# Graph attention inside a four-layer kernel: queries move from the free axis to the partitions, and part of the probabilities is turned by DMA

### Which function is being tuned?

```python
def _L1_gnn_ref(node_matrix, adjacency_matrix, Wks, Wqs, Wvs, Wo):
    ...
    adj = jnp.maximum(adjacency_matrix, eye)
    q = jnp.einsum('nd,hdk->hnk', node_matrix, Wqs)
    k = jnp.einsum('nd,hdk->hnk', node_matrix, Wks)
    v = jnp.einsum('nd,hdk->hnk', node_matrix, Wvs)
    scores = jnp.einsum('hqk,hmk->hqm', q, k) * kd ** (-0.5)
    scores = scores + IDENTITY_BIAS * eye - MASK_VAL * (1.0 - adj)
    att = jax.nn.softmax(scores, axis=-1)
    return jnp.einsum('hqm,hmk,hko->qo', att, v, Wo)
...
x = x + _L1_gnn_ref(_layernorm(x, axis=-1), adj, L1_gnn_Wks, L1_gnn_Wqs, L1_gnn_Wvs, L1_gnn_Wo)
```

### What was edited?

The scores are computed once, with 128 queries on the partitions and the 2048 keys of a head in four PSUM banks. One row step is one head and 128 queries; there are 128 steps. VectorE adds the mask, writes the masked scores to SBUF as f32 and takes their maximum, 1024 keys in one instruction; ScalarE takes one exponential over 2048 keys, with the row sum. The probabilities then have their queries on the partitions and have to be turned. Ten of the 16 key blocks are split into f16 parts first (ScalarE eight blocks and GpSimd two for the high part, GpSimd all ten for the low part) and turned by DMA; six are turned as f32 by TensorE and split from PSUM by ScalarE and VectorE. Products with the values follow three steps behind, as 48 matmuls of 64 columns per step. The early maxima are gone, and the value projections move into the first three steps.

```diff
-        EARLY = 2
+        STEPS = H * NT
         LAG = 3
-        SHIFT = 7
-        ROW_AT = SHIFT + 2
+        V_AHEAD = (0, NT - 6, NT - 3, NT)
...
+            def turn_high_part(t):
...
+                if t >= LAG:
+                    sp.wait_ge(heads_psum, t - LAG + 1)
+                sp.wait_ge(row_cast, t + 1)
+                sp.wait_ge(row_high, t + 1)
+                sp.dma_start_transpose(PAh[t % 3][:, 0:TURNED, :], PNh[t % 2]).then_inc(high_in[t % 3], 16)
+
+            def turn_low_part(t):
+                sp.wait_ge(row_low, t + 1)
+                sp.dma_start_transpose(PAl[t % 3][:, 0:TURNED, :], PNl[t % 2]).then_inc(low_in[t % 3], 16)
+
+            for t in range(STEPS):
+                turn_high_part(t)
+                if t >= 1:
+                    turn_low_part(t - 1)
...
+            def row_parts(t):
...
+                pool.wait_ge(row_exp, t + 1)
+                nc.gpsimd.tensor_copy(PNh[t % 2][:, CAST * P:TURNED * P], PF[t % 3][:, CAST * P:TURNED * P]).then_inc(row_cast, 1)
...
+                pool.wait_ge(row_high, t + 1)
+                nc.gpsimd.tensor_tensor(PNl[t % 2], PF[t % 3][:, 0:TURNED * P], PNh[t % 2], ALU.subtract).then_inc(row_low, 1)
...
+            def row_scores(t, chunks):
...
+                for c in chunks:
+                    keys = slice(c * C, (c + 1) * C)
+                    if t > 0:
+                        pe.wait_ge(row_read, 2 * (t - 1) + c // 2 + 1)
...
+                    pe.matmul(PS[c][:, :], QD[s][:, nodes], KS[s][:, keys], start=True, stop=False, skip_group_check=True)
+                    last = pe.matmul(PS[c][:, :], QL[s][:, nodes], KS[s][:, keys], start=False, stop=(i // TPC != c),
+                                     skip_group_check=True)
+                    if i // TPC == c:
+                        d = (i % TPC) * P
+                        last = pe.matmul(PS[c][:, d:d + P], eye_a[:, :], eye_b[:, :], start=False, stop=True, skip_group_check=True)
+                    last.then_inc(row_scored, 1)
+
+            def row_turned(t):
+                pe.wait_ge(row_exp, t + 1)
+                if t >= 1:
+                    pe.wait_ge(turn_low, t)
+                for n, j in enumerate(range(TURNED, NT)):
+                    q = n % TPC
+                    last = pe.transpose(PS[4 + n // TPC][:, q * P:(q + 1) * P], PF[t % 3][:, j * P:(j + 1) * P], identf[:, :])
+                last.then_inc(turn_psum, 1)
+
+            def row_products(t):
...
+                pe.wait_ge(turn_low, t + 1)
+                pe.wait_ge(high_in[a], 16 * (t // 3 + 1))
+                pe.wait_ge(low_in[a], 16 * (t // 3 + 1))
                 for j in range(NT):
...
+                    for n, (p, d) in enumerate(((PAh, 0), (PAh, HD), (PAl, 0))):
+                        last = pe.matmul(PS[O_BANKS[t // 2 % 2]][:, r * HD:(r + 1) * HD], p[a][:, j, :], V[:, j, h, d:d + HD],
+                                         start=(r == 0 and j == 0 and n == 0), stop=(j == NT - 1 and n == 2), skip_group_check=True)
+                last.then_inc(heads_psum, 1)
...
+            for t in range(STEPS):
+                for v in values_ahead(t):
+                    values(v)
+                row_scores(t, range(0, 2))
+                if t >= 1:
+                    row_turned(t - 1)
+                row_scores(t, range(2, NCH))
+                if t >= LAG:
+                    row_products(t - LAG)
+            row_turned(STEPS - 1)
...
+            def row_exps(t):
+                act.wait_ge(row_shift, t + 1)
+                act.activation(PF[t % 3], PF[t % 3], ACT.Exp, bias=RNEG[:, t % 4:t % 4 + 1],
+                               accum_out=RSUMS[:, t % 8:t % 8 + 1]).then_inc(row_exp, 1)
+
+            def row_high_part(t):
+                act.wait_ge(row_exp, t + 1)
...
+                act.activation(PNh[t % 2][:, 0:CAST * P], PF[t % 3][:, 0:CAST * P], ACT.Copy).then_inc(row_high, 1)
+
+            def turned_high(t):
...
+                act.wait_ge(turn_psum, t + 1)
...
+                act.activation(PAh[t % 3][:, TURNED:NT, :], bank_range(4, (NT - TURNED) * P).rearrange("p (j q) -> p j q", q=P),
+                               ACT.Copy).then_inc(turn_high, 1)
+
+            for t in range(STEPS):
...
+                if t >= 2:
+                    turned_high(t - 1)
+                row_exps(t)
+                row_high_part(t)
...
+            def row_maxima(t):
...
+                for n in range(2):
+                    cols = slice(2 * n * C, 2 * (n + 1) * C)
+                    dve.wait_ge(row_scored, NCH * t + 2 * n + 2)
+                    take_waits(n)
+                    dve.tensor_tensor_reduce(out=PF[t % 3][:, cols], in0=bank_range(2 * n, 2 * C), in1=MASK[:, i, cols],
                                              scale=1.0, scalar=-3e38, op0=ALU.add, op1=ALU.max,
+                                             accum_out=RMX[:, t % 2, n:n + 1]).then_inc(row_read, 1)
+                dve.wait_ge(row_read, 2 * (t + 1))
...
+                dve.tensor_reduce(RNEG[:, t % 4:t % 4 + 1], RMX[:, t % 2, :], AX.X, ALU.max, negate=True).then_inc(row_shift, 1)
+
+            def turned_low(t):
+                dve.wait_ge(turn_high, t + 1)
+                tt(PAl[t % 3][:, TURNED:NT, :], bank_range(4, (NT - TURNED) * P).rearrange("p (j q) -> p j q", q=P),
+                   PAh[t % 3][:, TURNED:NT, :], ALU.subtract).then_inc(turn_low, 1)
...
+            for t in range(STEPS):
...
+                row_maxima(t)
+                if t >= 2:
+                    turned_low(t - 1)
+                if t >= LAG and (t - LAG) % 2 == 1:
+                    take_heads((t - LAG) // 2)
```

More of the change, by code:

```diff
@@ L176, in gnn_moe_program, with bank_range @@
         GS = sb("GS", [P, 4, NT])
[L177 to L182, removed]
+        RMX = sb("RMX", [P, 2, 2])
+        RNEG = sb("RNEG", [P, 4])
+        RSUMS = sb("RSUMS", [P, 8])
+        RINV = sb("RINV", [P, 2, 2])
         idle_cells = sb("idle_cells", [P, NT])
-        ST_BANKS, O_BANKS, MAX_BANKS = (0, 1, 4, 7), (2, 3), (5, 6)
+        O_BANKS = (6, 7)
         QK = nc.dram_tensor("qk_scratch", [2, 2, H, HD, N], F16).ap()
-        PS = [ctx.enter_context(nc.psum_tensor(f"PS{b}", [P, C], F32)) for b in range(8)]
+        banks = ctx.enter_context(nc.psum_tensor("banks", [P, 8, C], F32))
+        PS = [banks[:, b, :] for b in range(8)]
+        def bank_range(b, cols):
+            return banks[:, b:b + 2, :].rearrange("p b n -> p (b n)")[:, 0:cols]
         dve_done = sem("dve_done")
@@ L328, in _ @@
                 sp.wait_ge(qk_stored[q], 33)
[L329 removed]
+            load_stack(0)
             for pair in range(1, H // 2):
@@ L333, in _ @@
                 sp.wait_ge(qk_stored[q], 32 * H // 2 + 1)
[L334 to L342, removed]
+            load_stack(1)
+            def turn_high_part(t):
+                if t == 0:
+                    for s in range(2):
+                        sp.wait_ge(v_psum[s], HT)
+                if t >= LAG:
[10 more added lines that the diff above has]
+                    turn_low_part(t - 1)
+                if t % NT == 1 and 1 <= t // NT < H - 1:
+                    sp.wait_ge(row_scored, NCH * NT * (t // NT))
+                    load_stack(t // NT + 1)
+                if t == STEPS - NT + 1:
+                    sp.wait_ge(row_scored, NCH * (STEPS - NT))
+                    load_weights(3, wo)
+            turn_low_part(STEPS - 1)
+            sp.wait_ge(heads_psum, STEPS)
             load_weights(4, w_ffn1)
@@ L386, in _ @@
                 nc.gpsimd.tensor_tensor(own_block, own_block, not_eye[:, :], ALU.mult).then_inc(eye_cleared, 1)
[L387 to L424, removed]
+            def row_parts(t):
+                if t >= 2:
+                    pool.wait_ge(high_in[(t - 2) % 3], 16 * ((t - 2) // 3 + 1))
+                pool.wait_ge(row_exp, t + 1)
+                nc.gpsimd.tensor_copy(PNh[t % 2][:, CAST * P:TURNED * P], PF[t % 3][:, CAST * P:TURNED * P]).then_inc(row_cast, 1)
+                if t == 1:
+                    for s in range(2):
+                        pool.wait_ge(v_psum[s], HT)
+                if t >= 2:
+                    pool.wait_ge(low_in[(t - 2) % 3], 16 * ((t - 2) // 3 + 1))
+                pool.wait_ge(row_cast, t + 1)
+                pool.wait_ge(row_high, t + 1)
+                nc.gpsimd.tensor_tensor(PNl[t % 2], PF[t % 3][:, 0:TURNED * P], PNh[t % 2], ALU.subtract).then_inc(row_low, 1)
@@ L595, in _, with project_pair @@
             xt, w = XT[2], W[2][1:]
[L596 to L604, removed]
+            def project_pair(pair):
                 for q in range(2):
@@ L623, in _ @@
[L623 to L633, removed]
@@ L636, in max_scores @@
-            def max_scores(n, s, g, q, rows_out, after=ROW_AT - SHIFT + 1):
-                b, i, c = (q + 1) % 2, g * TPC + q // NCH, q % NCH
-                pe.wait_ge(rmax_read[b], n * 8 + q // 2 + 1)
-                if q == after:
-                    pe.wait_ge(rrow_ready, rows_out)
```

(201 more changed lines are left out.)

161 lines of the change are left out of this document (49 added, 112 removed).

### What did one profiled run look like?

The page is one execution under the profiler, slowest core; times in us unless marked ns, Lnnn a source line. Parts: engine busy times, 40 slices in busy tenths (PEclk is TensorE's granted clock), DMA queues, the critical chain, the costliest instruction groups (busy, mean ns, idle before and its releaser), DMA issues.

```text
span 1229.5 us, 27550 instructions
## 1 busy us (share of the span) xinstructions
PE 1144.0 (93%) x10832; PEld 747.0 (61%) x10832; DVE 892.5 (73%) x2782; ACT 811.0 (66%) x1377; POOL 383.7 (31%) x358
## 2 busy tenths in 40 slices
PE   3989999789788989999999999999999999987998
PEld 2556666545343357777777777777777777765444
DVE  5556655545757978888888888888888884467777
ACT  3565655365443368888888888888888889934000
POOL 1100000020100125555555555555555556600000
PEclk9989999989989989999999999999999999987999
DMA  4199999510025200020200201102003000010000
GB/s 158 40 279 244 229 241 235 111 50 1 1 94 198 86 1 2 4 51 2 53 2 2 53 2 32 24 1 54 1 2 70 2 2 2 2 70 1 18 26 26
DMA packets 86993, 76.00 MB, mean 62 GB/s; under 512 B 70840, under 2 KB 76624, under 8 KB 84560
## 3 DMA queue, kind: packets, MB, share of 16 engines
q1 hardware_dynamic: 86864, 74.24, 24.0%
HBM read 38.58 MB, written 10.49 MB: 40 GB/s over the span
## 4 chain that ended last, share of the span: by engine, by line
PE 61%; DVE 6%; ACT 2%; issue 1%; POOL 1%; DMA 1%; SPq 0%; DVEq 0%
PE PS L439 10%; PE PS L678 9%; PE PS L668 9%; PE PS L662 8%; PE PS L663 8%; PE PS L643 8%; PE PS L680 5%; DVE arena L1282 2%; PE PS L742 1%; ACT arena L940 1%; PE PS L652 1%; DVE arena L1307 1%; POOL arena L408 1%; DVE arena L1039 1%; PE PS L666 1%
## 5 line engine op out<-in xcount | busy, mean ns | idle before, releaser
L408 POOL TENSOR_TENSOR arena<-arena 128x512 f16<-128x512 f32 x256 | 300.2, 1173 | 316.1 <-ACT arena L940 315.8
L1316 DVE CUSTOM_DVE_ANT_0 arena<-PS,MASK 128x512 bf16<-128x512 f32 x464 | 316.2, 686 | 86.6 <-issue 83.3
L939 ACT ACTIVATE arena<-PS 128x512 f32<-128x512 f32 x512 | 306.7, 599 | 69.3 <-PE PS L668 26.1
L439 PE MATMUL PS<-arena 128*128 128x512 f16 (+3 forms) x1584 | 322.3, 354 | 8.6 <-DVE arena L1045 3.0
L940 ACT ACTIVATE arena<-PS 128x512 f16<-128x512 f32 x512 | 304.3, 594 | 0.0
L678 PE MATMUL PS<-arena 128*128 128x129 f16 x2048 | 247.5, 221 | 2.0 <-POOL arena L408 1.3
L439 PEld LDWEIGHTS PS<-arena 128*128 128x128 f16 x1584 | 143.7, 100 | 169.7 <-issue 17.9
L680 PE MATMUL PS<-arena 128*128 128x65 f16 x2048 | 233.8, 193 | 0.0
L668 PEld LDWEIGHTS PS<-identb,MASK 128*128 128x128 bf16 x2048 | 152.0, 98 | 106.0 <-issue 0.3
L1333 DVE TENSOR_TENSOR arena<-arena 128x512 f16<-128x512 f32 x256 | 184.0, 719 | 29.2 <-ACT arena L940 29.1
L668 PE MATMUL PS<-identb,MASK 128*128 128x128 bf16 x2048 | 197.9, 219 | 0.0
(11 more groups left out here) (155 smaller groups left out, 1100.5 us busy)
## 6 DMA issues: line engine op xcount, KB each, us to landing
arena<-adj SPq DMA_DIRECT2D x16, 1024.0 KB, 7.1
arena<-qk_scratch SPq DMA_DIRECT2D x48, 256.0 KB, 5.1
MASK<-arena SPq DMA_DIRECT2D x16, 512.0 KB, 7.3
qk_scratch<-arena SPq DMA_DIRECT2D x16, 512.0 KB, 3.7
arena<-w_ffn SPq DMA_DIRECT2D x1, 2056.0 KB, 7.5
X<-x SPq DMA_DIRECT2D x2, 1024.0 KB, 7.0
y<-X SPq DMA_DIRECT2D x16, 128.0 KB, 1.7
arena<-w_gnn SPq DMA_DIRECT2D x1, 1536.0 KB, 7.1
```

The source lines that it names most:

```text
L408: nc.gpsimd.tensor_tensor(PL[b], PF[b], PH[b], ALU.subtract).then_inc(pl_ready[b], 1)
L439: last = pe.matmul(ps, left(a, k), right(b, k), start=(n == 1), stop=(n == 3 * KD), skip_group_check=True)
L939: act.activation(PF[j % 4], ps, ACT.Exp, scale=SCALE)
L1316: dve.tensor_tensor_reduce(out=MJUNK[b], in0=PS[MAX_BANKS[b]][:, :], in1=MASK[:, i, c * C:(c + 1) * C], scale=1.0, scalar=-3e38, op0=ALU.a ...
```

### What were the times without the change?

| what | before |
|---|---|
| time, median of 3 runs | 1232.63 us (1230.63 to 1236.63) |
| the profiled execution | 1231.26 us, its span 1229.5 us |
| PE, PEld busy over the span | 1144.0 us (93%), 747.0 us (61%) |
| DVE, ACT, POOL busy over the span | 892.5 us (73%), 811.0 us (66%), 383.7 us (31%) |
| DMA moved | 76.00 MB, mean 62 GB/s |
| granted TensorE clock, mean | 0.969 of full speed |
| chain that ended last | PE 61%, DVE 6%, ACT 2% |
| first value product of the attention | starts at 399.84 us |
| first turn of the attention's output | starts at 1080.87 us |
| 600 to 700 us, inside the attention | PE busy 100.00, DVE 82.69, ACT 88.89, POOL 54.47 us; clock 1.00 |

### What happened to the run time?

New time over old: 1.0557, so slower.

The kernel after takes 1301.56 us (median of 4 runs, 1296.53 to 1304.16) against 1231.63 us before: 1.0557 times as long, 95% interval 1.0510 to 1.0604. The profiled execution has a span of 1298.8 us against 1229.5 us.

The account below looks back on a forecast made before the run. It took a ring of waits to bound the attention: 5.45 us times 128 rows, 698 us, plus about 25 makes 723 in place of 681, minus 4 of early maxima: 1232.6 + 38 = 1270 us, range 1240 to 1302.

Parts of the forecast that it names:

- the ring: Attention row step: score halves, maximum, exponential and TensorE turns wait for one another; 5.45 us, times 128 rows 698 us.
- filling and draining: Filling with the values and draining through POOL, DMA and the last products, forecast to add about 25 us.
- the stage: Attention from first value product to first turn of its output: 681 us before, forecast to become 723 us.
- the pieces: Ring terms: turns 0.66, matmuls with tail 1.05, pass 1.26, reduction 0.19, exponential 2.0 and sum 0.1, hops 0.2 us.
- The one step with no row behind it: VectorE's pass over 1024 keys: 0.73 us for 512, plus 0.53 us for 512 elements more, 1.26 us.
- 640 KB per row: Probabilities turned by DMA in each row step, forecast to take about 3 us, inside the ring.
- the turns became the limit: Case of DMA turns limiting the attention: slower still, so the range reaches further up; slower overall was given 0.80.
- 4 had been forecast: Early maxima that go before the attention stage, forecast to save about 4 us.
- The way to the other side: Ring closing in 5.0 us, time ending near 1213 us; faster overall was given 0.15.
- the tail of the products and the hops: In the ring: a tail of 0.17 us after four score matmuls; hops and a first weight load 0.2 us.

### Why was the prediction right, and where its sum was off?

**The cause.** The kernel got slower, by 69.9 us (1231.6 to 1301.6), because the change puts the exponential of a row in a ring with the scores of the next. TensorE turned six blocks of row t between the two halves of the scores of row t+1; the turns wait for the exponential of row t, that waits for the maximum over all of row t, and that for the second half of its scores, which stands behind the turns of row t-1. One turn of the ring takes 5.39 to 5.44 us per 128 queries and head, where the kernel before needed 4.88 us for as much (four blocks of 1.22 us), though every engine has idle time in the ring. That is 0.53 us x 128 = 68 us. (Stalls of 27 us came on top, and were made up for by less filling and draining, 42 us where the kernel before had 681 - 625 = 56, and by 12 us less around the stage.) With the turns moved behind both halves and nothing else changed, the kernel took 1238.2 us; with the loads of the next head's queries and keys issued one per step in both, the same move was worth 76.4 us (1275.1 to 1198.8 us). With eight blocks turned by TensorE in place of six, the step grew to 5.60 to 5.66 us.

**The step was forecast right.** The forecast added up the ring from rows of the old trace and came to 5.45 us; the trace has 5.41 on the mean, 693 us for 128 rows against a forecast of 698. That the pieces could be taken from another layer of the same kernel (a maximum over 512 keys, an exponential over 2048) is what made this work: none of them was off by more than 0.15 us. The one step with no row behind it, 0.53 us for 512 keys more in one pass, came out too: a pass over 1024 keys takes 1.22 us where one over 512 took 0.69.

**What it left out: the burst of loads.** Six times 256 KB of the next head's queries and keys are issued by SyncE in one go, between the turns of two rows. They kept SyncE for 4.0 us, the turn behind them landed after 5.9 us where the median is 3.6, and the products and GpSimd waited: 27.0 us over six heads. The forecast said of DMA that 640 KB per row would take about 3 us, inside the ring, and that the time would grow if the turns became the limit. No row showed the 3 us; with the DMA engines' share at 0.78 between two bursts (546 to 592 us), a step of 5.41 us holds 4.2 us of their time. That is still inside the ring, so the common step is not touched. What the forecast did not ask is when other transfers are issued between the turns. With the loads issued one per step the kernel took 1275.1 us and every long step was gone. How much of a stall comes from SyncE being held and how much from crowded DMA engines stays open.

**What it mis-sized: filling and draining.** The forecast gave 25 us for both. The stage's 762.3 us less 128 common steps and less the stalls leaves 42 us. The values' products were moved into the first three steps, and their reads stand behind the exponentials in ScalarE's order. The timeline of the kernel after, at the first steps:

```profile
409.53 2.00 ACT L877 ACTIVATE arena<-arena,RNEG 128x2048 f32<-128x2048 f32 x1 [1.95 <-DVE RNEG L1267]
411.65 1.06 ACT L885 ACTIVATE arena<-arena 128x1024 f16<-128x1024 f32 x1
...
412.62 1.07 ACT L872 ACTIVATE arena<-banks 128x512 f16<-128x512 f32 x2
...
413.97 1.78 PE L433 MATMUL banks<-arena 128*128 128x512 f16 x6 [3.96 <-DVE arena L1246]
```

TensorE waited 3.96 us here, and 3.36 us a step later; the steps took 11.5, 12.9 and 6.7 us, 15 us more than three common ones. That the order of these reads is the cause is argued from the trace; no run tried another order. Against the 17 us more, the stage starts 8.5 us earlier where 4 had been forecast, and what follows it is 3.4 us shorter. So the predicted 1270 us became 1301.6: 27 us of stalls and 17 us of filling and draining on one side, 5 us of a shorter ring and some 8 us around the stage on the other. The measured time stands 0.4 us inside the range given, 1240 to 1302 us, and two of the four runs lie above it. The ring and the direction were reasoned; that the time still fell into the range was partly luck, since the largest term of the miss, the burst, was not in the sum.

**The way to the other side.** It was said that the time could end near 1213 us if the tail of the products and the hops were smaller than modelled. The ring was only 0.04 us shorter on the mean. The end of a matmul in a trace is a model (the Trainium skill says so in "Perfetto Trace Analysis", section "Tensor Engine Instruction (MATMUL, LD_WEIGHTS)"); here it served, since VectorE started 1.07 us after the second half of the scores where the modelled end gave 1.05.

**The idea of the change was not at fault.** With the two orders mended (turns behind the scores, one load per step) the same work takes 1198.8 us, 0.973 times the kernel before. What then holds a step of 4.85 us is not settled: GpSimd waits 163 us for DMA turns, and with eight blocks by DMA in place of ten the step falls to 4.61 us only (1172.1 us in all).

### What carries over to other kernels?

When a rewrite takes work off every engine, look for a ring before adding up engines: follow one row from an instruction back to the same instruction of the row before, through every engine's own order, and add the durations; if that sum is above the busiest engine's, it is the step, and a change of order inside one engine can open it. An instruction that waits for another engine's late result should stand behind all work of its engine that could go ahead. Transfers with a deadline and a bulk load on one issuing queue should be interleaved piece by piece.

### What was not expected of the hardware?

Moving the same 1.5 MB of queries and keys per head from one burst to single loads changed 27 us of stalls to none, with the DMA engines' share at about 0.8 in both. And a stall costs more than its wait. The windows of the kernel after around the long step at 625 us (length, then PE, PEld, DVE, ACT, POOL busy, granted clock, DMA share, GB/s):

```profile
616.00:625.00 9.00, 4.17 (x63) 2.74 (x63) 5.68 (x13) 6.14 (x7) 2.90 (x2) 0.90 1.11 238
625.00:629.00 4.00, 3.20 (x50) 2.85 (x51) 0.29 (x1) 0.86 (x1) 2.96 (x2) 0.50 1.30 158
```

After 4.62 us without work for TensorE its granted clock was 0.50 from 625 to 629 us, the 1.2 GHz level, and the 48 products took 2.72 us where they take 1.56 at 2.4 GHz.

Where the DMA engines' share was highest over 100 us of the attention (1.02, with the turns moved and the loads in pieces) they moved 163 GB/s, most of it f16 turns (640 KB in each step of 4.85 us, 135 GB/s). The 238 GB/s in the window above is with a burst of plain loads. The Trainium skill ("DMA: Bandwidth & Descriptors", section "Latency and other measured facts") gives 261 GB/s for DMA transposes in one other kernel; in no run here did a stretch made mostly of turns come near it, and the measured 163 GB/s decides for this shape.
